# A graph attention layer on eight cores: all masks on VectorE, a fourth PSUM bank for early h, and matmuls of ones in TensorE's idle stretches

## The chip, the cores and the metric

The kernel runs on the 8 cores of one Trainium2 chip. Each core owns 1024 of the 8192 rows of the graph and runs the same program on its own data; nothing is exchanged. The time is the device time of the slowest core, in microseconds (us). The engines are written as in the profile: PE (TensorE), DVE (VectorE), ACT (ScalarE), POOL (GpSimd) and SP (SyncE, here only a DMA queue).

## The reference, cut to what matters

```python
h = input @ W                                             # 8192 x 128
e = leaky_relu((h @ a_src)[:, None] + (h @ a_dst)[None, :], 0.2)
valid = (adj > 0) & (h.sum(axis=1) != 0)[None, :]         # 8192 x 8192
att = softmax(where(valid, e, NEG), axis=1)
att = where(valid, att, 0.0)
L = valid.sum(axis=1)
attention = where(att >= 1e-4, att, 0.0) * L[:, None]
attention = where((att.max(axis=1) > 1e-4)[:, None], attention, 0.0)
x = layernorm(x + elu(h + attention @ h))
```

The logits are a sum of a term of the row and a term of the column, so the exponentials factor: an entry is `max(rho_row, b_col)` times a factor of the column, and the entry counts where the adjacency mask is 1. The threshold 1e-4 of a row needs the row's whole sum first.

## The kernel before, in words

A core's 1024 rows are done in three **chunks** of 384, 384 and 256 rows (chunks 0, 1, 2). Each chunk runs over the 8192 columns in 64 **tiles** of 128. A tile (c, j) passes through two phases.

*Phase 1, the row sums.* The adjacency comes by DMA from POOL's queue in **units** of 4 tiles (chunk 0, numbers 0 to 15, each 128x1536) or 8 tiles (chunks 1 and 2, 128x3072 and 128x2048), into eight slots. A unit is turned in place into a mask of 0 and 1: on DVE (L763) for most units, on ACT (L705, a very steep sigmoid) for the units 9, 11, 13 and 14. DVE then makes the tile's weights `max(rho, b) * mask` (L866, into q_sb); four tiles of chunk 0 (19, 31, 43, 55) are made by POOL instead (L554, L558). ACT makes from the weights a 0/1 pattern of the branch of the leaky relu (L658, eight buffers), and PE adds both patterns up by small matmuls into stat_ps (L1241, L1249). Fourteen even tiles from 26 to 52 of chunk 0 are "direct": PE sums their weights themselves (L1256) and ACT makes no pattern. A unit's slot is loaded again when PE has added up its tiles, so POOL's loads (L498) wait for PE.

*Between the phases*, once per chunk, DVE reduces the sums (L884, L887, L889), POOL computes the row's threshold in eight tiny instructions (L575 to L589), DVE finishes it (L895, L898), PE spreads it over the partitions (L1282), and ACT copies it (L666, `tau_copy`).

*Phase 2, the products.* Weights below the threshold are set to zero, either by DVE alone (L877) or by ACT and POOL together (`over` L697, then L545); the string KEPT_TURNS says which. PE multiplies the kept weights by h (L1296, two instructions a tile). Phase 2 of a chunk runs interleaved with phase 1 of the next, some ten tiles ahead (`weights_until`). At the end stands the layer norm of the last rows.

The matrix h itself is made in 16 groups of four tiles by PE (L1165, 8 instructions a group), copied by ACT (L613) and scaled by POOL (L536). Groups 0 to 2 are made before the first row sums, the others after the tiles 2, 5, 8 and so on, each into one of three PSUM banks (`h_ps`, NHB = 3).

The order on each engine is the written order of its own block, and nothing is reordered. Semaphores join the engines; an engine waits at the head of its queue, and what stands behind it waits too. The small tables near the top of the program (POOLED, ACT_MASKED, GATE_AT, WARM and others) say at which tile each piece is issued. Nine matmuls of ones (`keep_busy`, L1143) stand at the start, before the first x arrives. A test whether the spread of the logits allows the factored form (`too_spread`, L833) reads a minimum that PE has turned by a transposition (L1216).

Of the kernel before, what the change touches and what calls it, by code (L numbers as in the profile page):

```python
# [6 lines left out]
P = 128  # L7
# [6 lines left out]
def factored_attention(nc, flag, xT, x_own, adjT, W_a, out):  # L14
# [27 lines left out]
    UT = UNIT_TILES  # L42
# [26 lines left out]
    WARM = (7, 1, 1)  # L69

# [11 lines left out]
    GATE_AT = 40  # L82
    ACT_MASKED = (9, 11, 13, 14)
    ACT_MASK_AHEAD = 7
# [9 lines left out]
    NHB = 3  # L94
# [5 lines left out]
    EDGE = float(2 ** 40)  # L100
# [5 lines left out]
    with ctx:  # L106
# [8 lines left out]
        edge_col = sb("edge_col", [P, 1])  # L115
# [61 lines left out]
        h_ps = [acc_ps[0], acc_ps[1], o_ps]  # L177
# [9 lines left out]
        edge_ready = sem("edge_ready")  # L187
# [42 lines left out]
        mask_act = sem("mask_act")  # L230
# [168 lines left out]
        def wait_mask(eng, n):  # L399

            acts = sum(k < n for k in ACT_MASKED)
            if n in ACT_MASKED:
                eng.wait_ge(mask_act, acts + 1)
            else:
                eng.wait_ge(mask_done, n + 1 - acts)

# [84 lines left out]
        def _(pool):  # L491
# [12 lines left out]
            nc.gpsimd.memset(edge_col[:, :], -EDGE / 2).then_inc(edge_ready, 1)  # L504
# [43 lines left out]
            def weights(j):  # L548
# [8 lines left out]
                wait_mask(pool, unit_of(0, j))  # L557
# [45 lines left out]
        def _(act):  # L603
# [155 lines left out]
        def _(dve):  # L759
# [7 lines left out]
            for bank in h_ps:  # L767
# [71 lines left out]
            def masks_ahead(c, j):  # L839
# [145 lines left out]
            for c in range(NC):  # L985
                for j in range(NT):
# [14 lines left out]
                    if j == GATE_AT:  # L1001
# [136 lines left out]
        def _(pe):  # L1138
            def keep_busy(times):

                ones = ones_col[:, :].broadcast_to([P, P])
                for _ in range(times):
                    nc.tensor.matmul(rho_ps[0][:, 0:P], ones, ones, start=True, stop=True)  # L1143

            pe.wait_ge(ones_ready, 1)
            keep_busy(WARM[0])
# [4 lines left out]
            keep_busy(WARM[1])  # L1151
# [291 lines left out]
```

## Time and profile before

| | us |
|---|---|
| median of 3 runs | 226.29 (225.16 to 228.49) |
| the profiled execution's own time | 224.3 |
| its span, from the first to the last instruction, slowest core (core 3) | 222.4 |
| spans of the other cores | 221.1 to 222.2 |

| engine | busy us | share of the span |
|---|---|---|
| PE (matmul) | 197.2 | 89% |
| DVE | 182.4 | 82% |
| ACT | 161.1 | 72% |
| POOL | 137.8 | 62% |

The shares are means over stages with different limits: until 24 us the kernel loads x, until 72 us it runs phase 1 of chunk 0, until 214 us the products, and then the last layer norm. A busy PE is not a PE at its peak, since matmuls are pipelined. In the timelines an instruction's time overlaps the next one's a little; where a price is needed, starts are compared.

### The profile page before, as it was taken

How to read it: one execution, taken by the hardware profiler on the slowest of the kernel's cores; microseconds unless marked ns; L12 is line 12 of the kernel's file. 1: busy time of each engine (PE TensorE's matmuls, PEld its weight loads, DVE VectorE, ACT ScalarE, POOL GpSimd, SP SyncE). 2: the span in 40 equal slices, each digit the busy share in tenths (PEclk: the TensorE clock that was granted, in tenths of full speed). 3: DMA queues.
4: the chain of work that ended last, by engine and by line, in shares of the span. 5: the costliest groups of instructions: out<-in, count | busy, mean ns of one | idle time of the engine just before them, and what ended most of it. 6: DMA issues, size and time to landing. Idle time of an engine off the chain costs nothing.

```text
span 222.4 us, 4638 instructions; the slowest of 8 cores (221.1 to 222.4 us)
## 1 busy us (share of the span) xinstructions
PE 197.2 (89%) x1635; PEld 132.1 (59%) x1635; DVE 182.4 (82%) x422; ACT 161.1 (72%) x326; POOL 137.8 (62%) x199
## 2 busy tenths in 40 slices
PE   8577939989997599999999999999999999999950
PEld 7015839856536446656566655666565657888830
DVE  2011999999992899999999499999999568999933
ACT  3121699999968889999999979999969917821010
POOL 2034397999751478888988876976938867920000
PEclk9999788999997559999999999999999999999995
DMA  6999999999699967755855414566600003000011
GB/s 139 323 281 191 157 153 154 144 140 154 88 146 146 153 115 126 126 85 96 141 97 94 83 24 88 94 97 94 97 1 1 0 4 94 1 0 3 35 41 32
DMA packets 6511, 22.47 MB, mean 101 GB/s; under 512 B 720, under 2 KB 1232, under 8 KB 6480
## 3 DMA queue, kind: packets, MB, share of 16 engines
q0 software_dynamic: 4608, 16.78, 48.9%
q1 hardware_dynamic: 1872, 5.31, 7.9%
q8 instruction: 15, 0.25, 0.5%
q14 instruction: 16, 0.13, 0.2%
HBM read 38.34 MB, written 0.52 MB: 175 GB/s over the span
## 4 chain that ended last, share of the span: by engine, by line
PE 64%; DVE 15%; DMA 6%; ACT 6%; POOL 3%; issue 3%; SPq 2%; DVEq 0%; ACTq 0%
PE acc_ps L1296 47%; DVE q_sb L866 8%; DMA q_sb<-in_xT 6%; PE stat_ps L1241 5%; PE tau_ps L1256 4%; PE stat_ps L1249 4%; DVE mask L763 3%; ACT branch L658 3%; POOL q_sb L545 3%; SPq L454 2%; PE acc_ps L1165 1%; ACT above L697 1%; DVE q_sb L877 1%; PE tau_ps L1203 1%; PE stat_ps L1266 1%
## 5 line engine op out<-in xcount | busy, mean ns | idle before, releaser
L1296 PE MATMUL acc_ps<-q_sb,hD 128*128 128x384 f32 (+1 forms) x384 | 123.4, 468 | 0.9 <-POOL q_sb L545 0.8
L658 ACT ACTIVATE branch<-q_sb,b_steep 128x384 bf16<-128x384 f32 (+1 forms) x178 | 94.5, 574 | 9.3 <-DVE q_sb L866 7.0
L545 POOL TENSOR_TENSOR q_sb<-q_sb,above 128x384 f32<-128x384 f32 (+1 forms) x94 | 83.7, 908 | 21.2 <-ACT above L697 19.4
L866 DVE SCALAR_TENSOR_TENSOR q_sb<-rho_ps,b_col,mask 128x384 f32<-128x384 f32 (+1 forms) x188 | 96.0, 560 | 0.1
L1296 PEld LDWEIGHTS acc_ps<-q_sb,hD 128*128 128x128 f32 x384 | 70.2, 192 | 34.3 <-POOL q_sb L545 9.5
L697 ACT ACTIVATE above<-tau_row,E_steep 128x384 bf16<-128x384 f32 (+1 forms) x94 | 54.6, 592 | 1.1 <-POOL q_sb L545 0.2
L1241 PEld LDWEIGHTS stat_ps<-mask_parts,mask 128*128 128x128 bf16 x512 | 29.0, 97 | 30.1 <-ACT branch L658 15.9
L1241 PE MATMUL stat_ps<-mask_parts,mask 128*128 128x4 bf16 (+1 forms) x512 | 32.1, 167 | 9.8 <-ACT branch L658 5.2
L877 DVE SCALAR_TENSOR_TENSOR q_sb<-tau_ps,E_even,q_sb 128x256 f32<-128x256 f32 (+1 forms) x70 | 32.9, 514 | 2.1 <-ACT tau_row L666 2.1
L498 POOL DMA_DIRECT2D mask<-in_adjT x32 | 20.0, 634 | 21.4 <-DMA q_sb<-in_xT 13.0
L1249 PE MATMUL stat_ps<-branch_parts,branch 128*128 128x7 bf16 x470 | 29.2, 167 | 0.0
L763 DVE TENSOR_SCALAR mask<-mask 128x1536 bf16<-128x1536 bf16 (+2 forms) x28 | 27.0, 965 | 0.1
L1249 PEld LDWEIGHTS stat_ps<-branch_parts,branch 128*128 128x128 bf16 x470 | 23.6, 96 | 0.0
L877 DVE SCALAR_TENSOR_TENSOR q_sb<-rho_ps,E_even,q_sb 128x384 f32<-128x384 f32 x28 | 16.6, 607 | 0.0
L536 POOL TENSOR_TENSOR hD<-hD,D_sb 128x512 f32<-128x512 f32 x14 | 15.3, 1108 | 0.2
L1165 PE MATMUL acc_ps<-W_a_sb,q_sb 128*128 128x128 f32 x88 | 14.2, 314 | 0.0
L1165 PEld LDWEIGHTS acc_ps<-W_a_sb,q_sb 128*128 128x128 f32 x88 | 12.5, 222 | 1.4 <-issue 1.3
L777 DVE COPY cols<-stat_ps 128x12 f32<-128x12 f32 x8 | 0.8, 162 | 13.3 <-PE stat_ps L1180 13.3
L1256 PE MATMUL tau_ps<-q_sb,D_sb 128*1 128x384 f32 x28 | 11.3, 484 | 0.0
L673 ACT COPY oT<-acc_ps 128x384 f32<-128x384 f32 (+1 forms) x3 | 1.3, 437 | 11.1 <-PE acc_ps L1296 11.1
L1194 PE MATMUL acc_ps<-q_sb,Wa 128*3 128x512 f32 x20 | 5.1, 592 | 3.9 <-DMA q_sb<-in_xT 3.8
L884 DVE TENSOR_REDUCE sums<-stat_ps 128x3 f32<-128x9 f32 (+1 forms) x3 | 0.5, 167 | 9.7 <-PE stat_ps L1249 9.7
(130 smaller groups left out, 120.3 us busy)
## 6 DMA issues: line engine op xcount, KB each, us to landing
mask<-in_adjT POOLq DMA_DIRECT2D x16, 384.0 KB, 8.0
mask<-in_adjT POOLq DMA_DIRECT2D x8, 768.0 KB, 7.4
q_sb<-in_xT SPq DMA_DIRECT2D x8, 512.0 KB, 9.3
mask<-in_adjT POOLq DMA_DIRECT2D x8, 512.0 KB, 5.7
q_sb<-in_x_own SPq DMA_DIRECT2D x1, 512.0 KB, 3.7
out_dram<-q_sb SPq DMA_DIRECT2D x2, 192.0 KB, 2.1
out_dram<-q_sb SPq DMA_DIRECT2D x1, 128.0 KB, 2.6
W_a_sb<-in_W_a SPq DMA_DIRECT2D x1, 65.0 KB, 2.3
```

Of the source, the lines that this page charges most:

```text
L498: pool.dma_start(mask_unit(n), adjT[c][n - UNIT0[c]]).then_inc(adj_loaded[slot(n)], 16)
L545: nc.gpsimd.tensor_tensor(place, place, above[:, m % NB, 0:WIDTHS[c]], ALU.mult)\
L658: nc.scalar.activation(branch[:, n % NV, 0:WIDTHS[c]], weights_of(c, j)[0], ACT.Sigmoid, bias=b_steep[:, j:j + 1], scale=STEEP).then_inc(b ...
L697: nc.scalar.activation(above[:, m % NB, 0:WIDTHS[c]], tau_row[:, c % 2, 0:WIDTHS[c]], ACT.Sigmoid, bias=E_steep[:, j:j + 1], scale=-STEEPER)\
L763: nc.vector.tensor_scalar(mask_unit(n), mask_unit(n), 0.0, None, ALU.is_gt)\
L866: nc.vector.scalar_tensor_tensor(out=place, in0=rho_ps[c % 2][:, 0:WIDTHS[c]], scalar=b_col[:, j:j + 1], in1=mask_of(c, j), op0=ALU.max, o ...
L877: nc.vector.scalar_tensor_tensor(out=place, in0=tau_ps[c % 2][:, 0:WIDTHS[c]], scalar=E_even[:, j:j + 1], in1=place, op0=ALU.is_le, op1=AL ...
L1165: last = nc.tensor.matmul(h_ps[g % NHB][:, t * F:(t + 1) * F], xT_sb[:, j * P:(j + 1) * P], W_sb[:, :], start=True, stop=True)
L1241: last = nc.tensor.matmul(stat[:, SK * i + 3:SK * i + (4 if direct else 7)], m[:, i * P:(i + 1) * P], mask_parts[:, j, 3:4 if direct else ...
L1249: last = nc.tensor.matmul(stat[:, SK * i:SK * i + 7], branch[:, at, i * P:(i + 1) * P], branch_parts[:, j, :], start=False, stop=(j == NT ...
L1256: last_direct = nc.tensor.matmul(k_ps[0:1, 0:WIDTHS[0]], D_sb[:, j, :], weights_of(c, j)[0], start=(j == DIRECT[0]), stop=(j == DIRECT[-1]))
L1296: nc.tensor.matmul(acc_ps[c % 2][:, 0:WIDTHS[c]], hD[:, j, :], weights_of(c, j)[0], start=(j == 0), stop=(j == NT - 1)).then_inc(mm_done, 1)
```

## The change

Five things change.

1. The units 9, 11, 13 and 14 lose their ACT instruction; DVE makes all 28 masks, each two tiles ahead of its unit. POOL's memset of the sigmoid's edge is gone, and whoever waited for either engine's mask now waits for DVE's count.
2. h gets a fourth bank, stat_ps[1], which chunk 1's sums use later: PE makes four groups of h before the first row sums, and every later group one step earlier. The first sums of chunk 1 wait until all of h is copied.
3. The transposition of the minimum moves behind the four groups, with ten matmuls of ones (128x128, into a free part of tau_ps) ahead of it.
4. From tile 57 of chunk 0 each tile's sums on PE have one matmul of ones ahead of them (seven tiles), each of the eight tiles of chunk 1 that are summed before the first product too, and three more stand between the last of those and the first product.
5. The two small DVE instructions of a chunk's gate are issued after tile 62 of chunk 1 and tile 30 of chunk 2, where both were at tile 40. Chunk 0 stays at 40.

```diff
+    WARM_START = 10
+    WARM_TILES, WARM_LEAD, WARM_LAST = 1, 1, 3
+    WARM_FROM = 57
...
-    GATE_AT = 40
-    ACT_MASKED = (9, 11, 13, 14)
-    ACT_MASK_AHEAD = 7
+    GATE_AT = (40, 62, 30)
...
-    NHB = 3
+    NRB, NHB = 3, 4
...
-        h_ps = [acc_ps[0], acc_ps[1], o_ps]
+        h_ps = [acc_ps[0], acc_ps[1], o_ps, stat_ps[1]]
+        rows_ps = h_ps[:NRB]
...
-                wait_mask(pool, unit_of(0, j))
+                pool.wait_ge(mask_done, unit_of(0, j) + 1)
...
-            def masks(n):
-
-                act.wait_ge(edge_ready, 1)
-                act.wait_ge(adj_loaded[slot(n)], lands(n))
-                nc.scalar.activation(mask_unit(n), mask_unit(n), ACT.Sigmoid, bias=edge_col[:, :],
-                                     scale=EDGE).then_inc(mask_act, 1)
-
             for j in range(NT):
-                if (j + ACT_MASK_AHEAD) % UT[0] == 0 and unit_of(0, j + ACT_MASK_AHEAD) in ACT_MASKED:
-                    masks(unit_of(0, j + ACT_MASK_AHEAD))
...
-                if j % UT[c] == UT[c] - MASK_LEAD and n + 1 < NU and n + 1 not in MASKED_LATE + ACT_MASKED:
+                if j % UT[c] == UT[c] - MASK_LEAD and n + 1 < NU and n + 1 not in MASKED_LATE:
                     masks(n + 1)
...
-                    if j == GATE_AT:
+                    if j == GATE_AT[c]:
                         row_gate(c)
...
-            def keep_busy(times):
+            def keep_busy(bank, times):
 
                 ones = ones_col[:, :].broadcast_to([P, P])
                 for _ in range(times):
-                    nc.tensor.matmul(rho_ps[0][:, 0:P], ones, ones, start=True, stop=True)
+                    nc.tensor.matmul(bank[:, P:2 * P], ones, ones, start=True, stop=True)
...
-            pe.wait_ge(least_ready, 1)
-            pe.wait_ge(K_ready, 2)
-            nc.tensor.transpose(k_ps[0:1, 0:P], d_least[:, :], ident[:, :]).then_inc(least_turned, 1)
-
...
                 if j == 0 and c == 1:
-                    pe.wait_ge(cols_copied, NQ + 1)
+                    pe.wait_ge(h_copied, NH)
...
             for g in range(NHB):
                 h_group(g)
+            pe.wait_ge(K_ready, 2)
+            keep_busy(k_ps, WARM_START)
+            pe.wait_ge(least_ready, 1)
+            nc.tensor.transpose(k_ps[0:1, 0:P], d_least[:, :], ident[:, :]).then_inc(least_turned, 1)
             for j in range(NT):
+                if j >= WARM_FROM:
+                    pe.wait_ge(h_copied, NH)
+                    keep_busy(o_ps, WARM_TILES)
                 if j == DIRECT_TURN_AT:
                     direct_turned()
                 row_stats(0, j)
...
                         for g in range(summed, due):
+                            if c == 0 and j == 0:
+                                keep_busy(o_ps, WARM_LEAD)
                             row_stats(g // NT, g % NT)
                             if g == NT + TAU_AFTER - 1:
                                 tau_to_all(0)
                         summed = due
+                        if c == 0 and j == 0:
+                            keep_busy(o_ps, WARM_LAST)
```

The order on DVE through the second half of chunk 0, up to the weights of tile (1, 0). The rows with q_sb are weights of tiles, those with mask are masks of units. Before, from the mask of unit 10 on:

```order
L763 TENSOR_SCALAR mask<-mask 128x1536
L866 SCALAR_TENSOR_TENSOR q_sb<-rho_ps,b_col,mask 128x384 x7
L763 TENSOR_SCALAR mask<-mask 128x1536
L866 SCALAR_TENSOR_TENSOR q_sb<-rho_ps,b_col,mask 128x384 x11
L763 TENSOR_SCALAR mask<-mask 128x1536
L866 SCALAR_TENSOR_TENSOR q_sb<-rho_ps,b_col,mask 128x384 x6
L763 TENSOR_SCALAR mask<-mask 128x3072
L866 SCALAR_TENSOR_TENSOR q_sb<-rho_ps,b_col,mask 128x384
```

And now, from the mask of unit 11 on (the line numbers are 20 lower, because the program is shorter above):

```order
L743 TENSOR_SCALAR mask<-mask 128x1536
L846 SCALAR_TENSOR_TENSOR q_sb<-rho_ps,b_col,mask 128x384 x3
L743 TENSOR_SCALAR mask<-mask 128x1536
L846 SCALAR_TENSOR_TENSOR q_sb<-rho_ps,b_col,mask 128x384 x4
L743 TENSOR_SCALAR mask<-mask 128x1536
L846 SCALAR_TENSOR_TENSOR q_sb<-rho_ps,b_col,mask 128x384 x4
L743 TENSOR_SCALAR mask<-mask 128x1536
L846 SCALAR_TENSOR_TENSOR q_sb<-rho_ps,b_col,mask 128x384 x3
L743 TENSOR_SCALAR mask<-mask 128x1536
L846 SCALAR_TENSOR_TENSOR q_sb<-rho_ps,b_col,mask 128x384 x6
L743 TENSOR_SCALAR mask<-mask 128x3072
L846 SCALAR_TENSOR_TENSOR q_sb<-rho_ps,b_col,mask 128x384
```

Runs of 7 and 11 weights are cut by masks into runs of 3 and 4. With the mask of unit 9, which stands further up, four masks more precede the weights of tile (1, 0).

The order on PE at the start of phase 1, from the spread of the row terms to the first row sums. Before:

```order
L1173 MATMUL rho_ps<-ident,cols 128x128 x4
L1216 MATMUL tau_ps<-ident,d_least 1x128
L1165 MATMUL acc_ps<-W_a_sb,q_sb 128x128 x8
L1165 MATMUL o_ps<-W_a_sb,q_sb 128x128 x4
L1241 MATMUL stat_ps<-mask_parts,mask 128x4 x3
```

And now:

```order
L1153 MATMUL rho_ps<-ident,cols 128x128 x4
L1145 MATMUL acc_ps<-W_a_sb,q_sb 128x128 x8
L1145 MATMUL o_ps<-W_a_sb,q_sb 128x128 x4
L1145 MATMUL stat_ps<-W_a_sb,q_sb 128x128 x4
L1123 MATMUL tau_ps<-ones_col 128x128 x10
L1289 MATMUL tau_ps<-ident,d_least 1x128
L1217 MATMUL stat_ps<-mask_parts,mask 128x4 x3
```

Four matmuls of h and ten of ones came in, and the transposition of d_least went behind them.

The order on PE from the spread of chunk 0's threshold to the first product. Before:

```order
L1282 MATMUL tau_ps<-ident,tau_sb 128x128 x3
L1241 MATMUL stat_ps<-mask_parts,mask 128x4 x3
L1249 MATMUL stat_ps<-branch_parts,branch 128x7 x3
L1241 MATMUL stat_ps<-mask_parts,mask 128x4 x3
L1249 MATMUL stat_ps<-branch_parts,branch 128x7 x3
L1241 MATMUL stat_ps<-mask_parts,mask 128x4 x3
L1249 MATMUL stat_ps<-branch_parts,branch 128x7 x3
L1296 MATMUL acc_ps<-q_sb,hD 128x384 x4
```

And now:

```order
L1258 MATMUL tau_ps<-ident,tau_sb 128x128 x3
L1123 MATMUL o_ps<-ones_col 128x128
L1217 MATMUL stat_ps<-mask_parts,mask 128x4 x3
L1225 MATMUL stat_ps<-branch_parts,branch 128x7 x3
L1123 MATMUL o_ps<-ones_col 128x128
L1217 MATMUL stat_ps<-mask_parts,mask 128x4 x3
L1225 MATMUL stat_ps<-branch_parts,branch 128x7 x3
L1123 MATMUL o_ps<-ones_col 128x128
L1217 MATMUL stat_ps<-mask_parts,mask 128x4 x3
L1225 MATMUL stat_ps<-branch_parts,branch 128x7 x3
L1123 MATMUL o_ps<-ones_col 128x128 x3
L1272 MATMUL acc_ps<-q_sb,hD 128x384 x4
```

Each tile's sums got one matmul of ones ahead, and three stand ahead of the first product; the tiles 57 to 63 of chunk 0 look the same.

## Rows read from the trace of the kernel before

**Rows 1.** The page's 40 slices of 5.56 us: PE's granted clock, in tenths.
```profile
PEclk9999788999997559999999999999999999999995
```

**Rows 2.** The cores: span of each and mean granted clock.
```profile
core 0: 221.5 us, clock 0.936
...
core 2: 222.2 us, clock 0.919
core 3: 222.4 us, clock 0.940
```

**Rows 3.** DVE's timelines of core 0, then core 2: start, time, instruction [idle before].
```profile
71.43 0.17 DVE L884 TENSOR_REDUCE sums<-stat_ps 128x3 f32<-128x9 f32 x1 [2.07 <-PE stat_ps L1249]
...
72.27 0.17 DVE L884 TENSOR_REDUCE sums<-stat_ps 128x3 f32<-128x9 f32 x1 [2.59 <-PE stat_ps L1249]
```

**Rows 4.** DVE's timeline of core 3, the end of chunk 0's phase 1.
```profile
31.68 0.27 DVE L833 TENSOR_REDUCE span<-tau_ps 1x1 f32<-1x128 f32 x1
...
51.73 1.25 DVE L763 TENSOR_SCALAR mask<-mask 128x1536 bf16<-128x1536 bf16 x1
...
62.84 0.55 DVE L763 TENSOR_SCALAR mask<-mask 128x1536 bf16<-128x1536 bf16 x1
63.31 3.24 DVE L866 SCALAR_TENSOR_TENSOR q_sb<-rho_ps,b_col,mask 128x384 f32<-128x384 f32 x6
...
67.62 0.62 DVE L866 SCALAR_TENSOR_TENSOR q_sb<-rho_ps,b_col,mask 128x384 f32<-128x384 f32 x1
72.21 0.17 DVE L884 TENSOR_REDUCE sums<-stat_ps 128x3 f32<-128x9 f32 x1 [3.97 <-PE stat_ps L1249]
```

**Rows 5.** ACT's timeline of core 3.
```profile
47.64 1.57 ACT L705 ACTIVATE mask<-mask,edge_col 128x1536 bf16<-128x1536 bf16 x1
...
65.98 2.65 ACT L658 ACTIVATE branch<-q_sb,b_steep 128x384 bf16<-128x384 f32 x5 [2.20 <-POOL q_sb L558]
...
79.18 1.14 ACT L658 ACTIVATE branch<-q_sb,b_steep 128x384 bf16<-128x384 f32 x2 [0.68 <-DVE q_sb L866]
...
128.63 0.51 ACT L658 ACTIVATE branch<-q_sb,b_steep 128x256 bf16<-128x256 f32 x1 [0.48 <-DVE q_sb L866]
```

**Rows 6.** POOL's timeline of core 3.
```profile
63.73 0.59 POOL L498 DMA_DIRECT2D mask<-in_adjT  x1 [1.51 <-PE stat_ps L1241]
```

**Rows 7.** The chain that ended last on core 3, between the phases: start, time, what.
```profile
76.52 0.46 ACT tau_row L666
```

**Rows 8.** PE's timeline of core 3.
```profile
31.47 0.21 PE L1241 MATMUL stat_ps<-mask_parts,mask 128*128 128x4 bf16 x3 [3.97 <-POOL branch_parts L442]
...
31.92 1.92 PE L1165 MATMUL acc_ps<-W_a_sb,q_sb 128*128 128x128 f32 x8
...
49.78 0.23 PE L1241 MATMUL stat_ps<-mask_parts,mask 128*128 128x4 bf16 x3 [0.42 <-ACT branch L658]
...
57.95 1.16 PE L1165 MATMUL acc_ps<-W_a_sb,q_sb 128*128 128x128 f32 x8
...
68.18 0.23 PE L1241 MATMUL stat_ps<-mask_parts,mask 128*128 128x4 bf16 x3 [0.20 <-ACT branch L658]
...
70.32 1.44 PE L1266 MATMUL stat_ps<-ones_col,direct_row 1*128 1x1 f32 x6
...
77.73 5.74 PE L1296 MATMUL acc_ps<-q_sb,hD 128*128 128x384 f32 x8
...
83.92 2.83 PE L1296 MATMUL acc_ps<-q_sb,hD 128*128 128x384 f32 x8
```

**Rows 9.** Windows, core 0 then core 2: length, five engines' busy, granted clock, DMA.
```profile
80.00:82.00 2.00, 2.00 (x26) 1.34 (x25) 2.00 (x5) 2.00 (x6) 1.47 (x2) 0.92 0.62 101
...
82.00:84.00 2.00, 2.00 (x26) 1.11 (x25) 2.00 (x4) 2.00 (x5) 1.72 (x2) 0.57 0.16 31
```

**Rows 10.** Groups of DVE instructions between 20 and 72 us: busy, mean ns | idle before.
```profile
L763 DVE TENSOR_SCALAR mask<-mask 128x1536 bf16<-128x1536 bf16 x12 | 10.1, 844 | 0.0
```

**Rows 11.** DVE's timeline of core 2.
```profile
43.18 2.47 DVE L763 TENSOR_SCALAR mask<-mask 128x1536 bf16<-128x1536 bf16 x1
```

More of the change, by code:

```diff
@@ L99, in factored_attention @@
     TINY = 1e-30
-    EDGE = float(2 ** 40)
     assert N * THR < 1
@@ L229, in factored_attention @@
         mask_done = sem("mask_done")
-        mask_act = sem("mask_act")
         q_done = sem("q_done")
@@ L397, in factored_attention @@
         BRANCHED = [g for g in range(NC * NT) if not is_direct(g // NT, g % NT)]
[L399 to L405, printed above, removed]
         def wait_weights(eng, c, j):
@@ L618, in _ @@
                 act.wait_ge(rows_done, g + 1)
-                nc.scalar.copy(sd_rows[:, g * 512:(g + 1) * 512], h_ps[g % NHB][0:ROWS, :])\
+                nc.scalar.copy(sd_rows[:, g * 512:(g + 1) * 512], rows_ps[g % NRB][0:ROWS, :])\
                   .then_inc(rows_copied, 1)
@@ L764, in masks @@
                   .then_inc(mask_done, 1)
-            for bank in h_ps:
+            for bank in rows_ps:
                 nc.vector.memset(bank[:, :], 0.0).then_inc(banks_zeroed, 1)
@@ L843, in masks_ahead @@
                     masks(n)
-                if j % UT[c] == UT[c] - MASK_LEAD and n + 1 < NU and n + 1 not in MASKED_LATE + ACT_MASKED:
+                if j % UT[c] == UT[c] - MASK_LEAD and n + 1 < NU and n + 1 not in MASKED_LATE:
                     masks(n + 1)
             def weights(c, j):
-                wait_mask(dve, unit_of(c, j))
+                dve.wait_ge(mask_done, unit_of(c, j) + 1)
                 if j == 0:
@@ L1138, in _ @@
         def _(pe):
-            def keep_busy(times):
+            def keep_busy(bank, times):
                 ones = ones_col[:, :].broadcast_to([P, P])
                 for _ in range(times):
-                    nc.tensor.matmul(rho_ps[0][:, 0:P], ones, ones, start=True, stop=True)
+                    nc.tensor.matmul(bank[:, P:2 * P], ones, ones, start=True, stop=True)
             pe.wait_ge(ones_ready, 1)
-            keep_busy(WARM[0])
+            keep_busy(rho_ps[0], WARM[0])
             pe.wait_ge(consts_ready, 3)
@@ L1150, in _ @@
             nc.tensor.transpose(k_ps[:, 0:P], W_sb[:, :], ident[:, :]).then_inc(WT_done, 1)
-            keep_busy(WARM[1])
+            keep_busy(rho_ps[0], WARM[1])
             pe.wait_ge(WT_copied, 1)
@@ L1154, in _ @@
               .then_inc(Wa_done, 1)
-            keep_busy(WARM[2])
+            keep_busy(rho_ps[0], WARM[2])
             pe.wait_ge(Wa_copied, 1)
@@ L1182, in turn_rows @@
                 last.then_inc(cols_done, 1)
-            pe.wait_ge(banks_zeroed, NHB)
+            pe.wait_ge(banks_zeroed, NRB)
             for g in range(NQ):
-                if g >= NHB:
-                    pe.wait_ge(rows_copied, g + 1 - NHB)
+                if g >= NRB:
+                    pe.wait_ge(rows_copied, g + 1 - NRB)
                 for q in range(QUADS):
@@ L1193, in _ @@
                         pe.wait_ge(x_loaded[b * 512 // XC], 16)
-                    last = nc.tensor.matmul(h_ps[g % NHB][32 * q:32 * q + 3, :], Wa[:, :],
+                    last = nc.tensor.matmul(rows_ps[g % NRB][32 * q:32 * q + 3, :], Wa[:, :],
                                             xT_sb[:, b * 512:(b + 1) * 512], start=True, stop=True)
```

3 lines of the change are left out of this document (removed).

## The prediction, made before the changed kernel was timed

> **What bounds the kernel now.** I read the slices first. The granted clock falls to half around slices 13 to 15, between 70 and 84 us, and dips before 35 us [rows 1]: the stretches in which the change places its ones. So the question is what those stretches cost the end.
>
> Second, the cores against each other. The first row sums (L884), the moment T at which chunk 0's phase 1 is over, come at 71.43 on core 0, 72.27 on core 2 and 72.21 on core 3 [rows 3, 4]. Taken from the spans [rows 2], and 222.4 for core 3, 150.1, 149.9 and 150.2 us remain. Everything behind T is a block of 150 us that the cores share. Core 0's clock was back soon after 80 us (0.92 over 80 to 82), core 2's not until after 83 (0.57 over 82 to 84) [rows 9], yet core 2's remainder is not the longer one. The slow clock at the first products costs the end nothing I can see.
>
> Third, why. ACT waits 0.68 before 79.18 and then for nothing until 128.63 [rows 5]: through chunk 0's products ACT sets the pace, its work starting when it has copied the threshold (76.52) [rows 7]. Behind that PE runs nearly without a gap to the end. So the end moves as T moves, and as the 4.3 us from T to 76.52 move.
>
> Fourth, what makes T. DVE finishes tile (1, 0) at 67.62 + 0.62 = 68.24 and then waits 3.97 us for PE [rows 4]. PE waits for ACT tile after tile, 0.20 each time [rows 8], and ACT had waited 2.20 us for POOL's tile 55 [rows 5], which stands behind a load that waited 1.51 us for PE's earlier sums [rows 6]. T has two candidates: the loop PE, POOL, ACT, PE that decides now, and DVE's own queue, 3.97 us behind it.
>
> **The change, part by part.**
>
> *Masks off ACT.* ACT loses 4 instructions of 1.57 us [rows 5], 6.3 us. Most of this is time ACT then spends waiting. On the path I count the one wait of PE that such an instruction caused, 0.42 us before 49.78 [rows 8]; from there to 66 us PE has work on hand.
>
> *Masks on DVE.* DVE gets four more of 128x1536. The twelve it makes now mean 844 ns [rows 10]. An instruction overlaps the next: 0.55 at 62.84, but the next starts 0.47 later [rows 4]. So 4 x (0.844 - 0.07) = 3.1 us. The spread is wide: 0.47 at the low end, 1.25 at 51.73 [rows 4], once 2.47 [rows 11]. I take the mean, since POOL is at work for part of that stretch and idle for part. Ends: 4 x 0.47 = 1.9 and 4 x 1.25 = 5.0. DVE has no idle time ahead of these masks to absorb this [rows 10], so DVE's candidate for T goes from 68.24 to 71.3 (70.1 to 73.2). The adjacency is no new wait: DVE takes each of these units later than ACT did, which took unit 9 at 47.64 without waiting [rows 5].
>
> On the masks a rule can be weighed. The rows show the same instruction at 0.55 and at 2.47 us. The Trainium skill ("SBUF — State Buffer", section "Who interferes with whom") says that DVE in its fast two-port forms and GpSimd take one shared port in turn, and the later one is blocked until the other's instruction ends. The trace agrees in kind; by that rule with POOL always first, DVE pays the upper end, 5.0, and the sum turns positive.
>
> *The fourth bank.* One group of h, 1.16 us for 8 instructions [rows 8], leaves PE's loaded stretch for a stretch in which PE waits: the last of the five groups issued after 46 us is gone. That is 1.1 us off the loop that decides now.
>
> *Ones at the start.* PE waits 3.97 us before 31.47, from 27.5 on, for POOL's parts [rows 8]. Into this go a group of h (1.1) and ten ones. A 128x128 matmul at full clock is 1.16 / 4 = 0.29, so ten are 2.9; the transposition's place ahead, some 0.2, comes free, and it follows at the end. 27.5 - 0.2 + 1.1 + 2.9 + 0.2 = 31.5, when POOL is ready. DVE reads the transposed minimum at 31.68 [rows 4]: cover, but by 0.2 us. If the clock were low there, ones would cost 1.92 / 4 = 0.48 [rows 8], ten 4.8, and DVE would stand 1.7 us at L833 with all weights behind it. PE has just been busy at full clock, so I take 0, ends 0 and 1.7. The clock after 31 us gains nothing: ACT is full there on every core.
>
> *Ones at the end of chunk 0.* A tile's period there is ACT's, 2.65 / 5 = 0.53 [rows 5], in which PE waits 0.20 and is done with its sums in about 0.2 [rows 8]; a one of 0.29 just fits, and the sums' wait falls away with it. Cost 0 at full clock. If they hold the clock, the row direct_turned, 1.44 at 70.32 [rows 8], halves: 0.7 off the deciding loop.
>
> *Ones before the products.* One per tile, under DVE's 3.24 / 6 = 0.54 a tile [rows 4]: 0. Three before the first product, 0.9 us on PE: ACT does not wait for that product, so 0 at the end; if that cover fails, 0.9.
>
> *Gates.* Two tiny DVE instructions change place while PE's products are the bound: 0, ends -0.1 and +0.1.
>
> **The sum.** The old loop would give T = 72.21 - 0.42 - 1.1 - 0.7 = 70.0. DVE's candidate is 71.3, so DVE decides: 72.21 to 71.3, a gain of 0.9 us. From T on nothing is shorter: the threshold passes through DVE's weights of (1, 1) to (1, 6), and the spread on PE, even at half its time, ends under them. On the profiled execution 224.3 - 0.9 = 223.4. That execution is 2.0 below the median of the runs shown, 226.29, against which I predict: 225.4 us.
>
> The clock is the other place for a rule. The row shows 5.74 us for the first 8 instructions of products at half clock and 2.83 at full clock [rows 8]. The Trainium skill ("TensorE: Matmul & The Clock Gate", section "Why this matters for your kernels") wants no idle gaps between bursts of matmuls, so that the fast clock is kept. By that rule the ones give back 2.9 us; by rows 2, 3 and 9 they give back none of it.
>
> **The rivals.**
>
> - *The ones pay at the products.* The half-clock stretch is on the path after all: gain 0.9 + 2.9, 222.5 us. For it: PE shows hardly any idle from 78 us on. Against it: cores 0 and 2, and ACT without a wait for 49 us. 0.10.
> - *DVE's masks meet POOL each time* (slower than before). The masks sit between DVE's weights, where POOL scales h and makes its own tiles. From 3.97 us for the four on, DVE's candidate passes the old T and the kernel gets slower; at 5.0, T is 73.2: +1.0, 227.3 us. For it: rows of 1.25 and 2.47. Against it: POOL waits 1.51 before 63.73 and has other gaps there. 0.22.
> - *The ones do not hold the clock* (the change does not do what it says). The tail's duty is short before tile 57 too. At half clock a one is 0.48 and with the sums 0.66 or so a tile against 0.53: seven tiles lose 0.9, and direct_turned stays at 1.44; the lead tiles lose some 0.3 more. T back near 72.3 and the spread late: +0.4, at most +1.5 with 1.4 us of ones ahead of the first product: 226.7 to 227.8. 0.10.
> - *The masks are cheap.* Between weights, with POOL waiting, they cost 0.47 each: DVE's candidate 70.1, the old loop 70.0: gain 2.1, 224.2 us. 0.18.
>
> **How the numbers follow.** The forecast, 225.4 (masks between 2.5 and 3.9 us: 224.8 to 226.2), has 0.40; with it the rivals make 1. The predicted time is the forecast's. The range reaches from between the cheap masks and the products' rival, 222.9, to the dear masks with some of the clock's rival, 227.7, and leaves out most of the 0.10 below and part of the 0.10 above. A measurement of this kernel tells 2%, about 4.5 us, from no change. None of the cases comes to 4.5 us; only the products' rival with cheap masks gets near it. Faster by over 2%: 0.05. Within 2%: 0.92. Slower by over 2%: 0.03.
>
> **What would show it.** Right: L884's wait is gone or below 1 us, T is 70.5 to 72 on all cores, the clock reads 1.00 through 70 to 84 us, and yet 150 us remain behind T. DVE's sixteen masks of 128x1536 sum to about 13.5 us. The first products take about 3 us for 8 instructions where their weights are ready, and wait for POOL where they are not. Wrong: a remainder well under 149 us (the clock counted), DVE idle over 2 us before L884 (the masks were not the bound), a wait at L833, or a clock of 0.50 at tile 57.

## The result: slower by 1.3%, where 0.4% faster was forecast

| | before | changed |
|---|---|---|
| median of 20 runs, us | 224.84 (223.11 to 228.49) | 227.86 (226.82 to 230.17) |
| ratio to the kernel before | | 1.0135 (1.011 to 1.0161) |
| profiled execution's own time, us | 224.3 | 228.34 |
| spans of the cores in it, mean and slowest | 221.8, 222.4 | 224.9, 226.5 |
| T, mean over the cores (range) | 71.8 (71.25 to 72.27) | 74.2 (73.05 to 75.69) |
| from T to the span's end, mean | 150.0 | 150.7 |

225.4 us was forecast, with 227.7 as the upper end, counted from 226.29, the median of the three runs then shown. Over twenty runs that median is 224.84, so the forecast gain of 0.9 us stands for some 223.9; that the measured time lies only just above the upper end is owed to the higher median. The loss of 3.0 us has two parts that the table shows: T, the first row sums, comes 2.4 us later, and 0.7 us was added behind T. In some executions of the versions below, pairs of cores ran at a granted clock near 0.83 and 13 to 20 us longer; averages over cores, and what is said of the time behind T, leave these cores out.

The page's slices of the granted clock come first, against [rows 1]:

```profile
PEclk9698899979995559999999999999999999999996
```

Around the ones at the start the clock reads a little higher (8 8 9 9 in the slices from 17 to 40 us, where 9 7 8 8 stood, on another core). Those at the end of chunk 0 did not hold it: the slices from 68 to 85 us stand at half clock, where before 72 to 83 did. By windows of 2 us on core 0 (length; busy time of PE, PEld, DVE, ACT, POOL; granted clock; DMA share and GB/s):

```profile
66.00:68.00 2.00, 1.16 (x14) 0.43 (x12) 2.00 (x5) 1.62 (x4) 0.00 (x0) 1.00 1.09 178
68.00:70.00 2.00, 1.75 (x23) 1.58 (x24) 2.00 (x5) 2.00 (x5) 0.61 (x1) 0.71 1.07 166
70.00:72.00 2.00, 2.00 (x24) 1.88 (x23) 2.00 (x4) 2.00 (x6) 0.00 (x0) 0.50 0.91 111
72.00:74.00 2.00, 2.00 (x14) 1.71 (x14) 0.99 (x2) 1.06 (x2) 0.00 (x0) 0.50 1.07 126
```

The clock falls just as the ones begin, and from then on PE has no free moment before T. PE's timeline of core 0 shows why this makes T late (L1123 is the ones, L1242 the row `direct_turned`, L1258 the threshold's spread; [rows 8]):

```profile
67.54 0.23 PE L1217 MATMUL stat_ps<-mask_parts,mask 128*128 128x4 bf16 x3 [0.69 <-ACT branch L647]
...
68.72 0.67 PE L1123 MATMUL o_ps<-ones_col 128*128 128x128 f32 x2
...
69.39 0.77 PE L1123 MATMUL o_ps<-ones_col 128*128 128x128 f32 x2
...
70.16 0.78 PE L1123 MATMUL o_ps<-ones_col 128*128 128x128 f32 x2
...
73.19 1.44 PE L1242 MATMUL stat_ps<-ones_col,direct_row 1*128 1x1 f32 x6
...
79.73 0.88 PE L1258 MATMUL tau_ps<-ident,tau_sb 128*128 128x128 f32 x3
```

A tile takes 0.77 us from ones to ones, against ACT's 0.53 before. Seven tiles of it and 1.37 for `direct_turned` lead from 68.72 to 75.5, just ahead of T at 75.69. DVE (core 0) waits for that, and ACT's copy waits for the spread, which it did not before ([rows 3, 4, 7]):

```profile
72.41 0.62 DVE L846 SCALAR_TENSOR_TENSOR q_sb<-rho_ps,b_col,mask 128x384 f32<-128x384 f32 x1
75.69 0.17 DVE L864 TENSOR_REDUCE sums<-stat_ps 128x3 f32<-128x9 f32 x1 [2.66 <-PE stat_ps L1225]
```

```profile
80.65 0.48 ACT L655 COPY tau_row<-tau_ps 128x384 f32<-128x384 f32 x1 [0.57 <-PE tau_ps L1258]
```

The copy starts 4.96 us behind T; before, it was 76.52 - 72.21 = 4.31. That is the 0.7 behind T. DVE itself is late too: tile (1, 0) ends at 73.03 on core 0, the latest, and between 70.6 and 72.5 on the other seven, where core 3 of before had 68.24. Its masks, grouped, between 20 and 74 us on core 0 (13.8 to 14.5 us in sum on the other seven), against twelve of 844 ns in [rows 10]:

```profile
L743 DVE TENSOR_SCALAR mask<-mask 128x1536 bf16<-128x1536 bf16 x16 | 15.5, 971 | 0.0
```

So two suspects stand side by side: the ones (theory A) and DVE's masks (theory B). Either could have set T.

### The profile page after: what moved, and what is told of

It reads as the page before. It is cut to its first block, busy times and chain, and to the rows that moved or that the text cites. A ratio compares the mean times of both kernels' runs of the same rounds, so it can differ in the third digit from the quotient of the medians.

```text
span 226.5 us, 4744 instructions; the slowest of 8 cores (223.8 to 226.5 us)
## 1 busy us (share of the span) xinstructions
PE 207.3 (92%) x1691; PEld 141.3 (62%) x1691; DVE 190.5 (84%) x426; ACT 155.9 (69%) x322; POOL 137.9 (61%) x198
## 4 chain that ended last, share of the span: by engine, by line
PE 57%; DVE 23%; DMA 5%; ACT 5%; POOL 3%; issue 3%; SPq 2%; DVEq 0%; ACTq 0%
PE acc_ps L1272 43%; DVE q_sb L846 13%; DVE mask L743 6%; DMA q_sb<-in_xT 5%; PE o_ps L1123 4%; PE stat_ps L1225 3%; PE stat_ps L1217 3%; POOL q_sb L534 3%; ACT branch L647 2%; ACT above L686 2%; SPq L444 1%; DVE q_sb L857 1%; PE tau_ps L1183 1%; PE stat_ps L1242 1%; POOL mask L488 0%
## 5 line engine op out<-in xcount | busy, mean ns | idle before, releaser
L1272 PE MATMUL acc_ps<-q_sb,hD 128*128 128x384 f32 (+1 forms) x384 | 121.1, 462 | 0.9 <-POOL q_sb L534 0.8
L686 ACT ACTIVATE above<-tau_row,E_steep 128x384 bf16<-128x384 f32 (+1 forms) x94 | 53.9, 584 | 1.1 <-POOL q_sb L534 0.2
L1217 PEld LDWEIGHTS stat_ps<-mask_parts,mask 128*128 128x128 bf16 x512 | 30.9, 99 | 26.0 <-ACT branch L647 12.2
L1217 PE MATMUL stat_ps<-mask_parts,mask 128*128 128x4 bf16 (+1 forms) x512 | 33.0, 168 | 4.7 <-ACT branch L647 2.9
L743 DVE TENSOR_SCALAR mask<-mask 128x1536 bf16<-128x1536 bf16 (+2 forms) x32 | 32.7, 1020 | 0.0
L1123 PE MATMUL o_ps<-ones_col 128*128 128x128 f32 x36 | 13.0, 476 | 0.0
L757 DVE COPY cols<-stat_ps 128x12 f32<-128x12 f32 x8 | 0.8, 163 | 13.9 <-PE stat_ps L1160 13.9
L1145 PE MATMUL acc_ps<-W_a_sb,q_sb 128*128 128x128 f32 x64 | 9.2, 292 | 0.0
L1174 PE MATMUL acc_ps<-q_sb,Wa 128*3 128x512 f32 x20 | 6.4, 778 | 3.0 <-DMA q_sb<-in_xT 3.0
L1145 PEld LDWEIGHTS acc_ps<-W_a_sb,q_sb 128*128 128x128 f32 x64 | 8.2, 203 | 1.3 <-ACT hD L602 1.3
L1123 PEld LDWEIGHTS o_ps<-ones_col 128*128 128x128 f32 x36 | 8.8, 311 | 0.0
```

The costliest lines, as they stand in the source:

```text
L686: nc.scalar.activation(above[:, m % NB, 0:WIDTHS[c]], tau_row[:, c % 2, 0:WIDTHS[c]], ACT.Sigmoid, bias=E_steep[:, j:j + 1], scale=-STEEPER)\
L743: nc.vector.tensor_scalar(mask_unit(n), mask_unit(n), 0.0, None, ALU.is_gt)\
L1123: nc.tensor.matmul(bank[:, P:2 * P], ones, ones, start=True, stop=True)
L1145: last = nc.tensor.matmul(h_ps[g % NHB][:, t * F:(t + 1) * F], xT_sb[:, j * P:(j + 1) * P], W_sb[:, :], start=True, stop=True)
L1217: last = nc.tensor.matmul(stat[:, SK * i + 3:SK * i + (4 if direct else 7)], m[:, i * P:(i + 1) * P], mask_parts[:, j, 3:4 if direct else ...
L1272: nc.tensor.matmul(acc_ps[c % 2][:, 0:WIDTHS[c]], hD[:, j, :], weights_of(c, j)[0], start=(j == 0), stop=(j == NT - 1)).then_inc(mm_done, 1)
```

## The experiments

| version | cores' mean span, us | ratio to before (95%) | T, us by core |
|---|---|---|---|
| before | 221.6 | 1 | 71.3 to 72.3 |
| changed | 224.4 | 1.0135 (1.011 to 1.0161) | 73.1 to 75.7 |
| no_tail_ones | 222.2 | 1.0036 (1.0006 to 1.0066) | 71.1 to 73.4 |
| masks_only | 222.0 | 1.0027 (0.9989 to 1.0065) | 70.9 to 73.3 |
| tail_ones_only | 223.2 | 1.0071 (1.0034 to 1.0107) | 72.1 to 73.9 |
| bank_start_gates | 220.8 | 0.9994 (0.9962 to 1.0025) | 69.7 to 70.7 |
| lead_ones_only | 223.0 | 1.0084 (1.0024 to 1.0143) | 71.6 to 73.9 |
| five_masks_on_act | 221.3 | 1.0009 (0.9946 to 1.0073) | 70.9 to 73.5 |
| all_but_masks_again | 222.6 | 1.0105 (1.001 to 1.02) | 70.4 to 75.1 |
| pool_three_tiles_again | 219.2 | **0.9894** (0.9848 to 0.994) | 68.7 to 71.6 |
| act_scales_three_tiles | 219.5 | **0.9892** (0.9828 to 0.9957) | 69.2 to 73.2 |

The mean span is over all timed runs, T from the one profiled. The versions below that the table leaves out have too few comparable executions for a ratio, so only their traces and spans are used. Between series on different chips the mean span of the kernel before went from 221.4 to 221.8, so differences of a few tenths across series mean little. In every version without ones on the lead tiles 149.7 to 150.3 us stand behind T.

### The parts by themselves

```diff
# no_tail_ones: the changed kernel with
-    WARM_TILES, WARM_LEAD, WARM_LAST = 1, 1, 3
-    WARM_FROM = 57
+    WARM_TILES, WARM_LEAD, WARM_LAST = 0, 0, 0
+    WARM_FROM = 64
```

> The changed kernel without the ones of chunk 0's last tiles, of the lead tiles and ahead of the first product; the rest of the change stays (masks on DVE, fourth bank, ones at the start, gates). Theory A, the ones run at half clock and set T: T (the first row sums, L864) falls from a mean of 74.2 to where DVE ends tile (1, 0) in the changed kernel, 70.5 to 73.0 by core, DVE's wait before the row sums goes from 2.3-2.8 us to under 1, and the copy of the threshold by ACT comes 4.8 us behind T again and not 5.5. Time: within 1 us of the kernel before (-1 to +1), some 2.5 us below the changed kernel. Theory B, the four masks on DVE set T: T stays at 74 and the time stays 3 us above the kernel before.

T fell to a mean of 72.4 and DVE's wait before it to 0.60 or 0.61 on all eight cores; the copy stood 4.30 behind T again. On core 3:

```profile
72.30 0.17 DVE L864 TENSOR_REDUCE sums<-stat_ps 128x3 f32<-128x9 f32 x1 [0.60 <-PE stat_ps L1225]
```

That is theory A for the larger part: the ones cost 224.4 - 222.2 = 2.2 us. What is left is DVE, which T now waits for: T is 0.6 us later than before (72.4 against 71.8), where the forecast for the whole change had it 0.9 earlier.

```diff
# masks_only: the kernel before with
-    ACT_MASKED = (9, 11, 13, 14)
+    ACT_MASKED = ()
```

> The kernel before with ACT's four masks given to DVE and nothing else. Theory A: the four masks cost DVE 2.3 to 4.8 us by core, so that DVE ends tile (1, 0) at 70.5 to 73; T is the later of that and of the old loop (71.8 less some 0.4): 71.5 to 73, time 0 to +1 us against the kernel before. Theory B: the masks make the whole loss, T 74, time +3 us. In both the sixteen masks of 128x1536 sum to 14-16 us where twelve took 10.

Theory A's numbers. The sixteen masks sum to 13.9 to 14.4 us by core where the twelve took 9.3 to 10.8: 3.6 to 4.6 us more. DVE becomes what T waits for, but only at the point where the old loop stood already: +0.3%, not told from none.

`tail_ones_only` puts the changed kernel's ones at the end of chunk 0 into the kernel before (the lines with WARM_TILES, WARM_LEAD and WARM_LAST of the change's diff, nothing else).

> The kernel before with the ones of tiles 57 to 63, the lead tiles and the three ahead of the first product, and nothing else; masks stay on ACT, three banks. Theory A: the clock falls to half ahead of these ones as it did before, a tile on PE then takes 0.77 us instead of 0.53, T rises by 1.5 to 2.5 us and the copy of the threshold comes 0.6 us later behind T: +2 to +3 us. Theory B: the ones fit in ACT's period and cost nothing, 0 us. A third reading, the ones fail to hold the clock only because PE waits longer for DVE's masks in the changed kernel: with ACT's masks the clock holds through 68 to 76, direct_turned takes 0.7 and not 1.44, and the kernel gains 0.7 us or more.

+1.6 us per core, somewhat under theory A's +2. `direct_turned` took 1.44 on six cores and 0.82 on two: there the clock fell only behind that row, at 71 and 73 us. The kernel before, without any ones, also has 0.82 on two cores.

`bank_start_gates` is the kernel before with the fourth bank, the ones at the start and the gates (the change's lines for these, masks on ACT, the other ones at 0).

> The kernel before with the fourth bank, the ones at the start and the gates' new tiles; masks stay on ACT, no ones at the end of chunk 0. By the sum of the prediction one group of h (1.1 us) leaves the loop that decides: T falls from 71.8 to 70.7 and the time by 1.1 us, as DVE ends only at 68.2. Rival: PE is not what limits that loop (it waits for ACT tile after tile), so T falls by 0 to 0.4 and the time does not move. In both, whatever chunk 0 does, 150 us stand behind T; if the gates cost or gain anything, that remainder shows it.

T fell by 1.5 us, more than forecast, and 150.0 stand behind it on average: the gates cost and gain nothing. Bank and start stand in one version, so the runs do not say which of the two gave the 1.5. The cores' mean span falls by 0.8 us, but the time does not, since it belongs to the slowest of eight cores. 18% of this version's core spans lie more than 1.5 us above their median, against 5 to 6% for the kernel before on the same chip; on another chip the kernel before itself reached 14%.

Together, in this order: 221.6, less 0.8 for bank, start and gates, plus 1.4 for the masks (220.8 to 222.2), plus 2.2 for the ones, is the changed kernel's 224.4. The parts are not worth the same in another order: with the masks on DVE, bank, start and gates gain nothing (222.0 in `masks_only`, 222.2 in `no_tail_ones`), since T then waits for DVE.

### The ones and the clock

```diff
# lead_ones_only: the changed kernel with
-    WARM_TILES, WARM_LEAD, WARM_LAST = 1, 1, 3
-    WARM_FROM = 57
+    WARM_TILES, WARM_LEAD, WARM_LAST = 0, 1, 3
+    WARM_FROM = 64
```

> The changed kernel without the ones of tiles 57 to 63, but with the one of each lead tile and the three ahead of the first product. Theory A (the lead's ones hold up the spread of the threshold, the tiles' ones hold up T): T as without any of them, a mean of 72.4; ACT's copy of the threshold 5.5 us behind T instead of 4.8, what stands behind T 150.7 us instead of 150.0; time +0.7 us against the kernel without these ones, that is +1.5 us against the kernel before. Rival: the 0.7 us belongs to T being late (loads and weights then stand differently), not to the lead's ones; then 150.0 stand behind T and the time is as without them.

T as without ones (mean 72.35), 150.7 behind it, 0.8 us per core above `no_tail_ones`. So the ones of the lead tiles make the 0.7 behind T, and those of tiles 57 to 63 the rest, 1.4.

```diff
# two_ones: bank_start_gates with
-    WARM_TILES, WARM_LEAD, WARM_LAST = 0, 0, 0
-    WARM_FROM = 64
+    WARM_TILES, WARM_LEAD, WARM_LAST = 2, 2, 3
+    WARM_FROM = 54
```

> Masks on ACT, fourth bank, ones at the start and gates as in the change; from tile 54 two matmuls of ones ahead of each tile's sums, two ahead of each lead tile, three ahead of the first product. Theory A, one of them per tile was too little work for the clock: it now stays at 1.00 through 68 to 80, a tile takes 2 x 0.33 + 0.17 = 0.83 us against ACT's 0.51, direct_turned 0.7 against 1.44; T 70.3 + 10 x 0.32 - 0.7 = 72.8; the first eight product instructions take 3 us instead of 5.8, and if the slow clock there costs the end nothing, 150 us or a little more stand behind T all the same; if it costs, 147 to 148. Theory B, matmuls of ones do not hold the clock however many: it falls near 68 again and a tile takes 1.3 us: T 76 or later.

Here, in its one execution, the clock held on all eight cores. PE's timeline of core 2:

```profile
70.31 0.69 PE L1147 MATMUL o_ps<-ones_col 128*128 128x128 f32 x4
70.93 0.82 PE L1266 MATMUL stat_ps<-ones_col,direct_row 1*128 1x1 f32 x6
...
76.47 0.52 PE L1282 MATMUL tau_ps<-ident,tau_sb 128*128 128x128 f32 x3
...
79.54 2.75 PE L1296 MATMUL acc_ps<-q_sb,hD 128*128 128x384 f32 x8
```

Everything that half clock had doubled is short: `direct_turned` 0.82 instead of 1.44, the spread 0.52 instead of 0.9, eight product instructions 2.75 instead of 5.74 [rows 8]. A tile takes 0.68 (less than the 0.83 I had worked out). And yet 149.9 to 150.2 us stand behind T. **The full clock at the first products is worth nothing at the end**: that settles the rival by which the ones would pay there. What it costs to hold it is 0.68 a tile against ACT's 0.51 in front of T: T is 73.3 on average, 3.0 us later than in `bank_start_gates`.

`all_but_masks` is the changed kernel with ACT's four masks put back. It was run twice.

> The whole change but for the masks, which stay on ACT: fourth bank, ones at the start, gates and all ones at the end. Theory: the ones alone run at half clock here too, T 70.3 + 1.2 to 1.8 = 71.5 to 72.1, and 150.7 us behind it: between 0 and +1 us against the kernel before, 2 to 3 us less than the changed kernel. Rival (without DVE's masks PE is never short of work before the ones, the clock holds): direct_turned takes 0.8 instead of 1.44, T 69.6 to 70.3, 150.0 behind it: -1 to -2 us against the kernel before.

> The whole change but for the masks, which stay on ACT, run once more. By the first run's cores at the usual clock (222.6 us on average, 220.8 without the ones at the end): the ones cost 1.8 us here; time +0.5 to +1.5 us against the kernel before, and so the masks cost the changed kernel the remaining 1.5 to 2.5. Rival: ones and masks only hurt together, then this is 0 or less.

222.6 us per core on average in both runs: 1.8 above `bank_start_gates`, as the theory has it, and 1.8 below the changed kernel. The time, 1.0105, is more than the +0.5 to +1.5 us expected, and its interval does not tell it from the changed kernel's. And one program lost the clock at different moments. Windows of core 3 and then of core 4 in the second run's profile:

```profile
66.00:68.00 2.00, 1.76 (x31) 1.45 (x29) 2.00 (x5) 2.00 (x5) 0.07 (x1) 1.00 0.96 154
68.00:70.00 2.00, 2.00 (x26) 1.80 (x25) 1.19 (x2) 1.82 (x4) 0.00 (x0) 1.00 1.12 160
```

```profile
66.00:68.00 2.00, 2.00 (x32) 1.73 (x32) 1.63 (x3) 2.00 (x5) 1.08 (x1) 1.00 0.99 172
68.00:70.00 2.00, 1.76 (x17) 1.37 (x16) 0.00 (x0) 2.00 (x5) 0.00 (x0) 0.59 1.08 169
```

Core 4, with PE busy for all of 66 to 68, lost the clock at some 68 us; core 3, with less, kept it past 70. T was 72.50 on the one and 70.37 on the other. `direct_turned` is 0.82 on four of the eight cores here, on two in `tail_ones_only`, on none in the changed kernel, on all with two ones a tile. But one per tile held the clock on no core up to the products: where the row is short, the clock fell behind it, at 70 to 75 us. Why one core loses it earlier than another the traces do not show; the time follows the core with the latest T.

### What a mask on DVE costs, and why

`pool_scales_little` is `no_tail_ones` in which POOL scales fewer columns of h and leaves the others unscaled:

```diff
+                wide = F if (g + 1) * HB <= NR else 8
...
-                nc.gpsimd.tensor_tensor(hD[:, tiles, :], source[:, tiles, :],
+                nc.gpsimd.tensor_tensor(hD[:, tiles, 0:wide], source[:, tiles, 0:wide],
```

> The changed kernel without the ones at the end of chunk 0, in which POOL scales from the third group on only 8 of each 128 columns of h (the other columns stay unscaled). Theory (a mask on DVE that meets a POOL instruction lasts until that instruction ends and 0.47 us more): nearly all masks of 128x1536 behind 40 us take 0.54, the sixteen sum to 9-11 us instead of 15.5, DVE is no longer what T waits for, T falls from 72.4 to 70.5 or lower. Rival (the long masks come from something else, the memory traffic of the adjacency or of PE): the sum stays at 14-16 us and T at 72 to 73.

Core 3, the masks between 20 and 70 us, here and then in `no_tail_ones`:

```profile
L744 DVE TENSOR_SCALAR mask<-mask 128x1536 bf16<-128x1536 bf16 x16 | 10.0, 627 | 0.0
```

```profile
L743 DVE TENSOR_SCALAR mask<-mask 128x1536 bf16<-128x1536 bf16 x16 | 14.2, 887 | 0.0
```

T is 69.8 to 70.4 and the spans of the profiled cores lie between 219.6 and 220.5. The long masks come from POOL's scaling. One pair of cores of `bank_start_gates` shows how, first core 0 and then core 1 (DVE, then POOL of the same core):

```profile
51.41 0.55 DVE L767 TENSOR_SCALAR mask<-mask 128x1536 bf16<-128x1536 bf16 x1
```

```profile
51.44 0.63 POOL L502 DMA_DIRECT2D mask<-in_adjT  x1 [1.09 <-PE stat_ps L1241]
52.10 1.05 POOL L540 TENSOR_TENSOR hD<-hD,D_sb 128x512 f32<-128x512 f32 x1
```

```profile
51.60 1.93 DVE L767 TENSOR_SCALAR mask<-mask 128x1536 bf16<-128x1536 bf16 x1
```

```profile
51.42 0.59 POOL L502 DMA_DIRECT2D mask<-in_adjT  x1 [0.88 <-PE stat_ps L1241]
52.03 1.05 POOL L540 TENSOR_TENSOR hD<-hD,D_sb 128x512 f32<-128x512 f32 x1
```

On core 0 the mask starts 30 ns before POOL issues a load, and takes 0.55. On core 1 it starts 180 ns behind it, sits through the issue and through the scaling that follows, which ends at 53.08, and ends 0.45 us later. Here the mask lasted until POOL was done and then about as long as it would have taken alone; 0.2 us of difference in arrival made 1.4. Which of the two goes first is a close thing: on core 7 the mask began 0.16 us behind the same issue and took 0.55, while the issue took 0.82 and the scaling came after both. In the traces of all versions, between 30 and 70 us, masks that overlap no POOL instruction took 0.54 to 0.56, masks that overlap an issue but no TENSOR_TENSOR of POOL at most 0.82, and every mask that took over 1.0 (nearly 500) overlaps such a TENSOR_TENSOR, in nearly all cases the scaling. So the scaling is what makes a mask long; the issue alone did not.

Cores 1, 2 and 6, which have the long mask here, had DVE's wait before the row sums down to 1.16 us; on the others it was 2.2 to 3.2. One meeting fits into that wait. More of them can make a late core, and not only by DVE's end: in `two_ones` core 0 met POOL at 39.2 and 52.1 us (1.41 and 1.69 instead of 0.55 and 0.54 on core 2), its weights ran 2.0 us later than core 2's from 54 us on, ACT got tile 55 from POOL 2.9 us later (67.38 against 64.48), and T was 75.7 against 72.7, though DVE waited over 5 us before the row sums on both. The late cores of the timed runs of `bank_start_gates` have no trace; that they come about in this way is an inference.

```diff
# five_masks_on_act: bank_start_gates with
-    ACT_MASKED = (9, 11, 13, 14)
+    ACT_MASKED = (9, 11, 13, 14, 15)
```

> The other direction: fourth bank, ones at the start and gates as in the change, and ACT makes a fifth mask (unit 15, two tiles ahead of POOL's tile 55, for which ACT waits 1.5 to 2.2 us there). Theory: on the cores whose DVE ends late (wait before the row sums 1.16 us) T falls by the mask that leaves DVE, 0.5 to 1.0 us, on the others by nothing; the slowest core sets the time, so it falls by 0 to 0.5 us against the version with four masks on ACT: 0 to -1 against the kernel before. Rival: ACT's wait is not free, because POOL's tile comes earlier than that and the 1.57 us shift every later pattern: T +0.5 to +1.5.

The rival's direction: 221.3 per core on average, 0.5 above `bank_start_gates` (another series; the ratios' intervals overlap). DVE waits 3 to 4 us before the row sums on every core, so the mask that it lost was worth nothing, and nothing points to ACT's fifth being free.

### Towards a faster version

Two versions take POOL's scaling away without leaving it out: ACT multiplies while it copies.

```diff
# act_scales_late (FROM = 7) and act_scales_most (FROM = 3): no_tail_ones with
...
+                if g >= ACT_SCALES_FROM:
+                    act.wait_ge(D_valid, 1)
+                    for i in range(HB):
+                        j = g * HB + i
+                        last = nc.scalar.activation(hD[:, j, :], h_ps[g % NHB][:, i * F:(i + 1) * F],
+                                                    ACT.Copy, scale=D_col[:, j:j + 1])
+                    last.then_inc(h_copied, 1)
+                    return
...
```

> The changed kernel without the ones at the end of chunk 0, in which ACT scales the groups of h from the seventh on while it copies them (four activations of 128x128 with the factor as their scale instead of one copy of 128x512), so that POOL has no work on h behind some 46 us. Theory (a mask on DVE waits for the POOL instruction it meets): the masks behind 46 us take 0.54, T falls from 72.4 to 70.2-70.8 on every core, the cores lie within 1 us of one another, and with 150.0 us behind T the slowest core comes to some 221 us: 1 to 2 us less than the kernel before, where the same masks with POOL's scaling cost 0.8 more than it. Rival (ACT becomes the bound): nine groups cost ACT 0.5 us each more, 4.8 us in a stretch where it waits some 8; if these do not fall into its waits, T rises to 73 to 75 and the time by 1 to 3 us.

> The same from the third group on. Theory: the collisions between 34 and 46 us go too (three masks of 1.2 to 1.5 become 0.54), but ACT is full there, so its patterns come later: T between 70 and 72. If ACT catches up before 60 us, as fast as the version from the seventh group on or faster by up to 0.5 us; if not, slower than that by 1 to 2 us.

The masks behind 44 us all took 0.54 on core 0, as expected, but T stood at 69.5 to 74.1 (222.0 per core, no less than before). The theory of the masks held, the forecast of T did not: ACT's timeline of core 0 names the next wait, POOL's tile 55.

```profile
65.50 1.63 ACT L656 ACTIVATE branch<-q_sb,b_steep 128x384 bf16<-128x384 f32 x3 [2.64 <-POOL q_sb L548]
```

From the third group on it was worse (224.0 per core): ACT was busy without a gap from 34 to 58 us on core 0, and then waited longer for POOL's tile 55, 3.51 us. Why that tile is late there was not followed up.

```diff
# pool_three_tiles: bank_start_gates with; act_scales_three_tiles: act_scales_late with
-    POOLED = (19, 31, 43, 55)
+    POOLED = (19, 31, 43)
```

> Fourth bank, ones at the start and gates, masks on ACT, and DVE makes the weights of tile 55 instead of POOL, so that ACT does not wait for POOL there. Theory: T is set by that wait on the cores with no collision: it falls from 70.3 to 69.2-69.8 there, on the cores where DVE is the bound it rises by up to 0.54; the slowest core, and so the time, stays within 0.5 us. Rival: POOL's tile is not what ACT is late for; T rises by 0.5 everywhere.

> Fourth bank, ones at the start and gates, masks on ACT, tile 55 on DVE, run once more. By the first run's cores at the usual clock (219.4 on average, against 220.8 with tile 55 on POOL): T 68.5 to 70.5 by core, time 1 to 2 us below the kernel before. Rival: the slowest of eight cores has a long mask as in the version with POOL's tile 55, and takes the gain: 0.

> All masks on DVE, no ones at the end, ACT scales h from the seventh group on, tile 55 on DVE: the two waits that the runs showed are both gone (the masks' for POOL, ACT's 2.6 us and more for POOL's tile 55). Theory: DVE ends tile (1, 0) at 67.8 + 0.5 = 68.3, T 68.5 to 70 on all cores, close together; 150 us behind it, slowest core 219.5 to 220.5, time 2 to 3 us below the kernel before. Rival: ACT, with 4.8 us of scaling more, is the next bound, T 70.2 as with POOL's tile: time 1 us below.

**Both are faster than the kernel before by 1.1%**, with intervals that end below 1, and so faster than the changed kernel too; it is still less than the 2% that the prediction took for what a measurement tells. For the first, no more than 0.5 us had been expected. On core 5 of `pool_three_tiles_again` ACT has no wait for POOL left at the end of chunk 0:

```profile
61.46 4.66 ACT L662 ACTIVATE branch<-q_sb,b_steep 128x384 bf16<-128x384 f32 x9
```

The nine patterns follow each other at 0.51 us where [rows 5] had a wait of 2.20 before five. T was 68.7 to 71.6, and DVE's wait before the row sums at most 0.92, so DVE is now the bound or close to it. In each case the one step of giving tile 55 to DVE is what gained (220.8 to 219.2 and 222.0 to 219.5 per core). The one keeps masks on ACT, the other has all on DVE, and they come to the same time; that it matters little who makes the masks once these waits are gone is a guess from two versions that differ in more than that. T in the second is spread more widely than I expected (69.2 to 73.2), and what spreads it was not followed up.

## Why the prediction was wrong

- **Ones at the end of chunk 0** failed: "a one of 0.29 just fits", cost 0. It took the room for a one from the full clock, and the clock from the hope that the ones hold it. At half clock a tile takes 0.77, and with the lead's ones the step cost 2.2 us per core. The mechanism stood among the rivals at 0.10, with too small a price: 0.66 a tile, and the seven tiles starting on the old schedule. In the changed kernel they started later, behind DVE's late masks (on core 0 PE waited 0.69 for work at 67.54), and PE had no idle time left to absorb them.
- **The spread of the threshold on PE** "ends under" DVE's weights: it did in the versions without lead ones (the copy 4.30 behind T) and with two of them at full clock (4.32), not with one at half clock (4.96). The forecast weighed the ones of the lead tiles at 0 under DVE's 0.54 a tile; at 0.77 they outlast it. +0.7.
- **Masks on DVE** was right in kind and too small: 3.1 us was taken, 3.6 to 4.6 us of busy time were measured in `masks_only`, on both sides of the 3.97 from which the rival of the dear masks (0.22) let the kernel get slower. DVE's end and 0.6 us behind it for ACT and PE, which I had not counted, give T at 72.4 in `no_tail_ones`, where 71.3 was forecast. So even without the ones the change would not have gained: 0.4% slower, where 0.4% faster was forecast. The rule weighed there (the Trainium skill, "SBUF — State Buffer", section "Who interferes with whom") agrees with the rows of core 1 above, where the mask came later and was held up. What I gave too little weight is that a mask can lose twice, to POOL's issue of a load and to the scaling behind it, and then costs 1.4 us more.
- **The fourth bank**, with the ones at the start, took 1.5 us off T where 1.1 was forecast, as long as the masks stayed on ACT; in the change itself DVE decides, and it gained nothing there. **Ones at the start** cost nothing on core 0 of the changed kernel (ten in 2.40 us from 27.66, the minimum read at 31.52 without a wait), and **the gates** nothing.
- **A block of 150 us behind T, whatever the clock** held in every version without lead ones, and in `two_ones` with the clock at full through the products. The rule weighed there (the Trainium skill, "TensorE: Matmul & The Clock Gate", section "Why this matters for your kernels") asks for no idle gaps between bursts of matmuls. The 2.9 us that it was to give back did not come: `two_ones` held the clock and gained none of them. And on core 4 above the clock fell with PE busy by the profile throughout the 2 us before, so idle gaps were not the whole story here.
- The signs that were named for "wrong" showed it: DVE idle over 2 us before the row sums, the clock at half through the ones. The forecast's T of 70.5 to 72 missed on every core.

## What to carry to other kernels

Price filler work at the slow clock first: if it only fits at the clock that it is meant to secure, it is a loss on every core where it fails, and a kernel on eight cores pays for the worst of them. Ask what the fast clock would buy at the end before paying for it: here halving 5.7 us of products bought nothing. And before moving work to an engine that shares something with another one, look at its shortest and its longest instruction in the trace and find what the long ones overlap; here that told more than their mean.

## What the runs showed that was not expected

- The same program lost the full clock at 68 us on one core and at 75 on another (`all_but_masks`, second run), with the first of its ones at 65.5 us on a core that kept it past 70 and 66.1 on one that did not; a busier PE in the 2 us before was no guard.
- A mask on DVE that came 0.18 us behind an issue of a load on POOL took 1.93 us instead of 0.55, since POOL's scaling went ahead of it too; one that came 0.16 behind took 0.55.
- A change that lowers most cores by 1 us can leave the time where it was: in `bank_start_gates` the median core fell from 221.5 to 220.5, the mean of the slowest of eight from 223.0 only to 222.6.
